# Slot results stored in slot order, and gathered by the combining pass

## The chip, the cores and the metric

The kernel runs on one core of a Trainium2 chip. The metric is the device time of one execution in microseconds (us), as the median of the runs.

## The reference

The input x is 16 sequences of 256 tokens with 128 channels, 4096 tokens in all. Two layers follow one another. The change lies in layer 0, in the feed-forward part, a mixture of experts:

```python
h = _layernorm(x, ln2_g, ln2_b).reshape(B * S, D)
logits = h @ gate_w + gate_b                       # 8 experts
topv, topi = jax.lax.top_k(logits, 2)
gw = jax.nn.softmax(topv, axis=-1)
ew = jnp.sum(jax.nn.one_hot(topi, E, dtype=h.dtype) * gw[..., None], axis=1)
hid = jax.nn.relu(jnp.einsum('td,edf->etf', h, W1) + b1[:, None, :])
out_e = jnp.einsum('etf,efd->etd', hid, W2) + b2[:, None, :]
moe = jnp.einsum('etd,te->td', out_e, ew)
return x + moe.reshape(B, S, D)
```

The hidden width is 512. Outside it the layer computes `x = x + s * silu(that)`, where s is the result of a recurrent branch, and then a layer norm for layer 1.

## The kernel before

The program is a row of phases; each is left by all engines together, with a DRAIN on each engine and a clearing of semaphores. The phases are setup, pre0, attention 0, `phase_moe`, `phase_combine`, pre1, attention 1 and ffn1. Only `phase_moe` and `phase_combine` are touched.

**Routing** (`phase_moe`, mostly on VectorE, DVE). For each token the two best experts are found. Each of the 8192 (token, choice) pairs gets a place: the pairs are laid out by expert, each expert's list rounded up to whole slots of 128 rows, 72 slots in all. `at_i` holds each pair's place, as an integer. Matches against the places, summed by matmuls, turn this round: for each row of each slot the pair that lies there (`pair`), the token whose row is to be fetched (`token_i`), and the row of `y_scr` to which the result goes (`to_i`, which is out of bounds for an empty row, so that nothing is written). Row 2t + k of `y_scr` belongs to token t's choice k. The semaphore `indexed` (L1447) releases the gathers.

**The slot loop.** Each slot's 128 rows pass through one expert. For slot j:

- GpSimd (POOL) gathers the 128 rows of 512 B from `hn_scr` in HBM into `blk[j % 6]`, by one indirect DMA (L1368), up to six slots ahead.
- TensorE (PE) turns the block (L1528), ScalarE (ACT) moves it out (L1470), PE multiplies by the 512 columns of W1 (L1537, tiles p_ha and p_hd), ACT and DVE take two chunks each out with bias and relu (L1477, L1458), PE multiplies by W2 (L1548 for the bias, L1551), and ACT copies the result to `y_out[j % 6]` (L1484, semaphore `y_ready`).
- PE's order is turn(j + 1), hidden(j), output(j - 1).
- SyncE (SP) fetches the expert's W1, 256 KB, into one of three buffers `w1_now` (L1350). It loads the expert's number into a register first. Fetch j waits for hidden(j - 3) to be done with the buffer.
- POOL scatters `y_out` to `y_scr`, by an indirect DMA of 128 rows (L1374). In POOL's program gather(j + 6) stands ahead of scatter(j). The semaphores `sent` tell ACT that a `y_out` is free again.

**The combining pass** (`phase_combine`). Tokens are taken in 8 groups of 512, four tiles of 128. SP loads both rows of each token of a group in one plain DMA of 512 KB into `both[g % 2]` (L1607); ACT weighs them by the gates (L1664), DVE adds (L1622, L1623), ACT takes a tanh (L1675), DVE updates x and takes its statistics (L1629 to L1640), POOL raises the variance to the power -1/2 (`pow`, L1613), and DVE writes the normed rows (L1646). DVE's order is update(g), add(g + 1), norm(g). ACT's order is weigh(g + 1), tanh(g).

Of the kernel before, what the change touches and what calls it, by code (L numbers as in the profile page):

```python
# [20 lines left out]
F32 = mybir.dt.float32  # L21
BF16 = mybir.dt.bfloat16
I32 = mybir.dt.int32
ALU = mybir.AluOpType
# [9 lines left out]
NT = 4  # L34
# [73 lines left out]
class Shared:  # L108
# [13 lines left out]
    def sb(self, ctx, name, shape, dt=F32):  # L122
        return ctx.enter_context(self.nc.sbuf_tensor(self.name(name), shape, dt))
# [15 lines left out]
def build(nc, x, vecs, b1v, mats, w1, w2, b2, gate_w, rows, gate_b, w4, consts, more, out):  # L139
    with ExitStack() as top:  # L140
        S = Shared(nc)
        T = x.shape[0]
        S.NG, S.NSEQ, S.NTILE, S.out = T // GROUP, T // L, T // TILE, out


        S.q_scr = [nc.dram_tensor(f"q_scratch{l}", [SLOTS, DK, H, T], BF16).ap() for l in range(2)]
        S.k_scr = [nc.dram_tensor(f"k_scratch{l}", [SLOTS, DK, H, T], BF16).ap() for l in range(2)]


        S.hn_scr = nc.dram_tensor("hn_scratch", [T, D], F32).ap()  # L150
        S.w1_dram = w1
        S.y_scr = nc.dram_tensor("y_scratch", [2 * T, D], F32).ap()
        S.x_all = S.sb(top, "x_all", [P, S.NTILE, D])
        S.y_all = S.sb(top, "y_all", [P, S.NTILE, D])
        S.s_all = S.sb(top, "s_all", [P, S.NTILE, D])
        S.v_all = S.sb(top, "v_all", [P, S.NTILE, H, VW])


        S.ks = [S.sb(top, f"ks{u}", [P, H, L], BF16) for u in range(2)]
        S.qs = [S.sb(top, f"qs{u}", [P, H, L], BF16) for u in range(2)]  # L160

        S.vec = S.sb(top, "vec", [P, NVEC])
        S.b1c = S.sb(top, "b1c", [P, E * FC])
        S.mat = S.sb(top, "mat", [P, len(MATS), D])
        S.row = S.sb(top, "row", [P, len(ROWS_BC), D])
        S.gb_row = S.sb(top, "gb_row", [P, E])
        cst = S.sb(top, "cst", [P, 2, P])
        S.ident, S.center = (cst[:, i, :] for i in range(2))
        S.ident_b = S.sb(top, "ident_b", [P, P], BF16)
        S.m_half = S.sb(top, "m_half", [P, 8])  # L170
        S.eps_c = S.sb(top, "eps_c", [P, 1])
        S.quarter = S.sb(top, "quarter", [P, 1])
        S.one = S.sb(top, "one", [P, 1])
        S.hb_r = S.sb(top, "hb_r", [P, 1])
        S.hb_i = S.sb(top, "hb_i", [P, 1])
        S.c4 = S.sb(top, "c4", [P, 1])

        S.wgu_t = S.sb(top, "wgu_t", [P, 2, I2])
        S.wd_t = S.sb(top, "wd_t", [P, 3, D])
        S.stats_ready = S.sem("stats_ready")  # L180
        S.x_in, S.w_in, S.w4_in, S.moe_in = (
            S.sem(n) for n in ("x_in", "w_in", "w4_in", "moe_in"))


        with ExitStack() as layer0:
            S.rows = S.sb(layer0, "rows", [P, S.NTILE, ROW])
            S.gw_sb = S.sb(layer0, "gw_sb", [P, E])
            S.gcol = S.sb(layer0, "gcol", [P, E])
            S.gshift = S.sb(layer0, "gshift", [P, E])
            S.b2_parts = S.sb(layer0, "b2_parts", [3, E, D], BF16)  # L190
            S.ones_b = S.sb(layer0, "ones_b", [P, P], BF16)
            S.before_b = S.sb(layer0, "before_b", [P, P], BF16)
            S.more = S.sb(layer0, "more", [P, NMORE])
            S.wo_g, S.xbias_g = S.sb(layer0, "wo_g", [P, ROW]), S.sb(layer0, "xbias_g", [P, E])
            S.logits = S.sb(layer0, "logits", [P, S.NTILE, E])
            S.gates = S.sb(layer0, "gates", [P, 2, S.NTILE])
            S.w2_sb = S.sb(layer0, "w2", [P, E, FC, D])


            with nc.cleanup_on_exit():  # L200
                phase_setup(S, x, vecs, b1v, mats, w1, w2, b2, gate_w, rows, gate_b, w4, cst, consts, more)
            with nc.cleanup_on_exit():
                phase_pre0(S)
            with nc.cleanup_on_exit():
                phase_attention(S, 0)
            with nc.cleanup_on_exit():
                phase_moe(S)
            with nc.cleanup_on_exit():
                phase_combine(S)
        with nc.cleanup_on_exit():  # L210
            phase_pre1(S)
        with nc.cleanup_on_exit():
            phase_attention(S, 1)
        with nc.cleanup_on_exit():
            phase_ffn1(S)
# [1051 lines left out]
def phase_moe(S):  # L1267
# [4 lines left out]
    with ExitStack() as ctx:  # L1272
# [10 lines left out]
        above = sb("above", [P, N, E])  # L1283
        nb, ends, start, one8 = sb("nb", [P, E]), sb("ends", [P, E]), sb("start", [P, E]), sb("one8", [P, E])
        place, picked = sb("place", [P, N, E]), [sb(f"picked{k}", [P, N, E]) for k in range(2)]
        at, at_i = sb("at", [P, 2, N]), sb("at_i", [P, 2, N], I32)
        lo_i, hi_i = sb("lo_i", [P, 2, N], I32), sb("hi_i", [P, 2, N], I32)
        lo, hi = sb("lo", [P, 2, N]), sb("hi", [P, 2, N])
        by_row = S.y_all[:].bitcast(BF16).rearrange("p n (k c) -> p (n k) c", c=P)
        by_slot = sb("by_slot", [P, 2 * N, 2, NSLOT], BF16)  # L1290
        passed = sb("passed", [P, NSLOT, E])
        slot_e, slot_e_i = sb("slot_e", [P, NSLOT]), sb("slot_e_i", [P, NSLOT], I32)
        block_of, pair, empty = sb("block_of", [P, NSLOT]), sb("pair", [P, NSLOT]), sb("empty", [P, NSLOT])
        pair_i, token_i, to_i = (sb(n, [P, NSLOT], I32) for n in ("pair_i", "token_i", "to_i"))

        U = 6
        blk = [sb(f"blk{i}", [P, D]) for i in range(U)]
# [46 lines left out]
        @block.sync  # L1344
        def _(sp):
            def fetch(j, r, nth):
                e = expert(sp, j)
                if nth is not None:
                    sp.wait_ge(h_full, nth)
                sp.dma_start(w1_now[r % 3][:], S.w1_dram[:, bass.ds(e, 1), :].rearrange("p o f -> p (o f)")  # L1350
                             ).then_inc(w1_in[r % 3], 16)

            sp.wait_ge(listed, 1)
            for r in range(U):
                fetch(r, r, r - 2 if r >= 3 else None)
            with sp.Fori(1, ROUNDS) as round_:
                for r in range(U):
                    j = round_ * U + r
                    fetch(j, r, j - 2)

        @block.gpsimd
        def _(pool):
            last_token, last_row = pool.to_reg(S.hn_scr.shape[0] - 1), pool.to_reg(S.y_scr.shape[0] - 1)

            def gather(j):
                if j >= U:
                    pool.wait_ge(turned, j - U + 1)
                pool.indirect_dma_start(  # L1368
                    blk[j % U][:], None, S.hn_scr, bass.IndirectOffsetOnAxis(ap=token_i[:, j:j + 1], axis=0),
                    bounds_check=last_token, oob_is_err=False).then_inc(blk_in[j % U], 16)  # L1370

            def scatter(j):
                pool.wait_ge(y_ready, j + 1)
                pool.indirect_dma_start(  # L1374
                    S.y_scr, bass.IndirectOffsetOnAxis(ap=to_i[:, j:j + 1], axis=0), y_out[j % U][:], None,
                    bounds_check=last_row, oob_is_err=False).then_inc(sent[j % U], 16)

            pool.wait_ge(indexed, 1)
            for j in range(U):
                gather(j)  # L1380
            for j in range(NSLOT):
                if j + U < NSLOT:
                    gather(j + U)
                scatter(j)
            for r in range(U):
                pool.wait_ge(sent[r], 16 * ROUNDS)

        @block.vector
        def _(dve):
# [50 lines left out]
            dve.wait_ge(spread, 1)  # L1440
            st.link(dve.tensor_scalar(block_of[:], p_list[:, 1, :], float(2 * P), -float(2 * P), ALU.mult, ALU.add))
            st.link(dve.tensor_tensor(pair[:], block_of[:], p_list[:, 0, :], ALU.add))
            st.mark(dve.tensor_scalar(empty[:], pair[:], 0.0, float(4 * P * N), ALU.is_lt, ALU.mult))
            st.link(dve.tensor_scalar(pair_i[:], pair[:], 0.0, None, ALU.max))
            st.mark(dve.tensor_scalar(token_i[:], pair_i[:], 1, None, ALU.logical_shift_right))
            st.link(dve.tensor_tensor(to_i[:], pair[:], empty[:], ALU.add))
            dve.sem_inc(indexed, 1)  # L1447

            dve.wait_ge(exp_ready, 1)
            st.link(dve.tensor_scalar(den[:], ex[:], 1.0, None, ALU.add))  # L1450
# [131 lines left out]
def phase_combine(S):  # L1582
# [4 lines left out]
    with ExitStack() as ctx:  # L1587
# [9 lines left out]
        both_weighed, acc_ready, tanh_ready, var_ready, rstd_ready, normed = (  # L1597
            sem(n) for n in ("both_weighed", "acc_ready", "tanh_ready", "var_ready", "rstd_ready", "normed"))
        block = ctx.enter_context(nc.Block())
        y_v = S.y_scr.rearrange("(t p k) c -> p t k c", p=P, k=2)  # L1600

        @block.sync
        def _(sp):
            for g in range(NG):
                if g >= 2:
                    sp.wait_ge(acc_ready, g - 1)
                sp.dma_start(both[g % 2][:], y_v[:, g * NT:(g + 1) * NT]).then_inc(both_in[g % 2], 16)  # L1607

        @block.gpsimd
        def _(pool):  # L1610
            for g in range(NG):
                pool.wait_ge(var_ready, g + 1)
                pool.tensor_tensor(rstd[:], ve[:], S.m_half[:, 0:NT], ALU.pow).then_inc(rstd_ready, 1)  # L1613

# [43 lines left out]
        def _(act):  # L1658
            def weigh(g):
                u = g % 2  # L1660
                act.wait_ge(both_in[u], 16 * (g // 2) + 16)
                for n in range(NT):
                    for k in range(2):
                        last = act.activation(both[u][:, n, k, :], both[u][:, n, k, :], ACT.Copy,  # L1664
# [502 lines left out]
```

## Time and profile before

| | |
|---|---|
| median of 3 runs | 1283.62 us (1283.3 to 1284.9) |
| time of the profiled execution | 1286.37 us |
| its span in the trace | 1284.6 us |
| slot loop, first to last bias matmul | 500.8 to 682.6 us |
| combining pass, first load to last normed tile | 691.3 to 749.6 us |
| busy: PE, DVE, ACT, POOL | 909.3, 893.9, 607.6, 424.2 us |

The span is what the trace covers of the profiled execution, whose own time is 1.8 us longer. Starts in the rows are us from the span's start.

### The profile page before, as it was taken

Reading aid. Unit: us, or ns where it says so; the run is one execution under the profiler, and the core shown is the slowest. Engines: PE = TensorE matmul, PEld = TensorE weight load, DVE = VectorE, ACT = ScalarE, POOL = GpSimd, SP = SyncE. Lnnn points to the kernel's source line nnn. Section 1 sums busy time; section 2 is a strip of 40 time slices with the busy share of each in tenths; the row PEclk is TensorE's granted clock in tenths of the full one; section 3 lists DMA queues with packets and bytes.
Section 4 is the critical chain, followed back from the end, with each engine's and each line's share of the span. In section 5 each row is a group of like instructions: output and inputs, shape, how many; then the busy total and the mean of one; then the engine's idle time right before and its main releaser. Section 6 shows DMA issues by size and latency. Waiting matters only on the chain. (4 is left out here: it accounts for less than half of the span.)

```text
span 1284.6 us, 25820 instructions
## 1 busy us (share of the span) xinstructions
PE 909.3 (71%) x6984; PEld 590.5 (46%) x6985; DVE 893.9 (70%) x1961; ACT 607.6 (47%) x1243; POOL 424.2 (33%) x662
## 2 busy tenths in 40 slices
PE   1566739999999336999992035439999999566663
PEld 1243415555555115888872023215555555234443
DVE  8689857888888494222222947757888887399984
ACT  1376726666666202554543436626666666212221
POOL 5255312333333104777772210001111111144441
PEclk9988759999999756999996568759999999788887
DMA  5033242233231003544452204462232231000000
GB/s 196 18 119 126 98 83 52 59 65 69 59 69 40 9 1 104 162 148 146 145 145 69 82 1 147 159 136 52 51 61 52 51 63 26 1 9 8 16 17 17
DMA packets 109344, 94.11 MB, mean 73 GB/s; under 512 B 8546, under 2 KB 96229, under 8 KB 109174
## 3 DMA queue, kind: packets, MB, share of 16 engines
q1 hardware_dynamic: 103680, 83.30, 24.9%
q0 software_dynamic: 4608, 8.93, 2.4%
q10 hardware_dynamic: 1014, 1.39, 0.3%
q8 instruction: 18, 0.29, 0.1%
q14 instruction: 24, 0.20, 0.1%
HBM read 59.24 MB, written 34.08 MB: 73 GB/s over the span
## 5 line engine op out<-in xcount | busy, mean ns | idle before, releaser
L1070 DVE TENSOR_REDUCE neg_max<-bank 128x2 f32<-128x512 f32 x512 | 331.6, 687 | 79.9 <-PE bank L1183 79.4
L1160 ACT ACTIVATE pr<-score 128x512 f32<-128x512 f32 x512 | 278.2, 596 | 155.5 <-PE score L1223 155.3
L1183 PE MATMUL bank<-ks,qs 96*128 96x256 bf16 x1024 | 167.2, 284 | 24.9 <-DMA qs<-q_scratch 24.9
L1223 PE MATMUL score<-qs,ks 128*128 128x256 bf16 x1024 | 159.6, 278 | 4.5 <-DMA qs<-max_rows 2.2
L1237 PE MATMUL p_o<-pr,vs 128*9 128x256 f32 x2048 | 159.6, 384 | 0.4 <-ACT pr L1160 0.4
L1458 DVE TENSOR_SCALAR hid<-p_hd,b1c 128x128 f32<-128x128 f32 x144 | 43.9, 347 | 146.1 <-PE p_hd L1537 146.1
L1223 PEld LDWEIGHTS score<-qs,ks 128*128 128x128 bf16 x1024 | 79.1, 98 | 125.7 <-ACT pr L1160 85.4
L1183 PEld LDWEIGHTS bank<-ks,qs 96*128 96x128 bf16 x1024 | 99.2, 100 | 47.0 <-issue 25.9
L1015 POOL TENSOR_TENSOR max_parts<-neg_max,one 128x16 bf16<-128x16 f32 x64 | 13.8, 215 | 316.1 <-DVE neg_max L1070 316.1
L1368 POOL DMA_INDIRECT blk<-hn_scratch,token_i x72 | 73.9, 1026 | 77.7 <-DVEq L1447 56.1
L1551 PE MATMUL p_y<-w,hid 128*128 x576 | 83.9, 289 | 0.0
L1374 POOL DMA_INDIRECT y_scratch<-y_out,to_i x72 | 72.9, 1012 | 25.5 <-issue 19.0
L1551 PEld LDWEIGHTS p_y<-w,hid 128*128 128x128 f32 x576 | 70.2, 192 | 4.8
L1477 ACT ACTIVATE hid<-p_ha,b1c 128x128 f32<-128x128 f32 x144 | 45.0, 363 | 43.4 <-PE p_hd L1537 43.4
L1470 ACT ACTIVATE h_t<-p_t,vec 128x128 f32<-128x128 f32 x72 | 33.1, 460 | 61.7 <-PE p_t L1528 60.4
L2063 PE MATMUL p_gate<-wgu_t,xq_t 128*128 128x352 f32 x64 | 33.5, 662 | 34.1 <-DVE hg L1950 27.9
L1834 PE MATMUL p_x<-cst,xn 128*128 128x128 f32 x32 | 7.6, 385 | 67.4 <-POOL xn L1725 67.4
L1237 PEld LDWEIGHTS p_o<-pr,vs 128*9 128x9 f32 x2048 | 31.3, 88 | 43.6 <-issue 27.6
L1537 PE MATMUL p_ha<-h_t,w_now 128*128 128x128 f32 x288 | 48.2, 291 | 0.7
L1537 PE MATMUL p_hd<-h_t,w_now 128*128 128x128 f32 x288 | 44.8, 279 | 0.0
L2022 ACT ACTIVATE th<-p_gate 128x704 f32<-128x704 f32 x16 | 12.1, 757 | 68.0 <-PE p_gate L2063 68.0
L1153 ACT COPY o_raw<-p_o 128x512 f32<-128x512 f32 x64 | 37.7, 589 | 5.9 <-PE p_o L1237 5.3
(278 smaller groups left out, 1752.9 us busy)
## 6 DMA issues: line engine op xcount, KB each, us to landing
w_now<-w_dram SPq DMA_DIRECT2D x72, 256.0 KB
ks<-k_scratch SPq DMA_DIRECT2D x64, 192.0 KB, 3.4
qs<-q_scratch SPq DMA_DIRECT2D x64, 192.0 KB, 3.8
k_scratch<-parts SPq DMA_DIRECT2D x16, 384.0 KB, 2.7
q_scratch<-parts SPq DMA_DIRECT2D x16, 384.0 KB, 2.6
k_scratch<-parts SPq DMA_DIRECT2D x16, 256.0 KB, 2.2
q_scratch<-parts SPq DMA_DIRECT2D x16, 256.0 KB, 2.4
both<-y_scratch SPq DMA_DIRECT2D x8, 512.0 KB, 3.7
```

The lines of the kernel that those rows point to most:

```text
L1070: dve.tensor_reduce(neg_max[:, i // HALF, :, i % HALF:i % HALF + 1], bk[:].rearrange("p (q t) -> p q t", t=L), AX.X, ALU.max, negate=True) ...
L1153: act.copy(o_raw[:, two, :], p_o[:, two, :]).then_inc(o_moved, 1)
L1160: act.activation(pr[s % N_PR][:, 2 * k:2 * k + 2, :], score[k][:], ACT.Exp, scale=SCALE).then_inc(exp_done, 1)
L1183: last = pe.matmul(bk[:, qt * L:(qt + 1) * L], qs[u][0:MAX_ROW, i, qt * P:(qt + 1) * P], ks[u][0:MAX_ROW, i, :], start=True, stop=True)
L1223: last = pe.matmul(score[k][:, j, :], ks[u][:, h, kt * P:(kt + 1) * P], qs[u][:, h, :], start=True, stop=True)
L1237: last = pe.matmul(p_o[32 * j:32 * j + VW, hg, :], vs[u][:, kt, hg * JT + j, :], pr[s % N_PR][:, j, :], start=kt == 0, stop=kt == 1)
L1368: pool.indirect_dma_start(blk[j % U][:], None, S.hn_scr, bass.IndirectOffsetOnAxis(ap=token_i[:, j:j + 1], axis=0), bounds_check=last_toke ...
L1374: pool.indirect_dma_start(S.y_scr, bass.IndirectOffsetOnAxis(ap=to_i[:, j:j + 1], axis=0), y_out[j % U][:], None, bounds_check=last_row, o ...
L1458: last = dve.tensor_scalar(hid[r % 2][:, f, :], part(r, f), S.b1c[:, bass.ds(e * FC + f, 1)], 0.0, ALU.add, ALU.max)
L1477: last = act.activation(hid[r % 2][:, f, :], part(r, f), ACT.Relu, bias=S.b1c[:, bass.ds(e * FC + f, 1)])
L1537: last = pe.matmul(part(r, f), w1_now[r % 3][:, f * P:(f + 1) * P], h2_t[r % 2][:], start=True, stop=True)
L1551: last = pe.matmul(dst, hid[r % 2][:, f, :], S.w2_sb[:, bass.ds(e, 1), f, :].rearrange("p o c -> p (o c)"), start=False, stop=f == FC - 1)
```

## The change

`y_scr` gets a row for each row of each slot (9216), in slot order. A slot's result leaves by a plain DMA, which SP issues three slots behind the weight fetch. POOL's program in `phase_moe` keeps the gathers alone. `to_i` and `empty` are gone, and `at_i`, which routing computes anyway, is kept for the combining pass. There POOL fetches the rows by indirect DMAs, one for each tile and choice: eight of 128 rows of 512 B for each group. SP has no part in the pass any more. The gathers of group g + 2 stand ahead of pow(g) in POOL's program.

```diff
-        S.y_scr = nc.dram_tensor("y_scratch", [2 * T, D], F32).ap()
+        S.y_scr = nc.dram_tensor("y_scratch", [NSLOT * SLOT, D], F32).ap()
...
+            BEHIND = 3
+
+            def store(j, r):
+                sp.wait_ge(y_ready, j + 1)
+                sp.dma_start(S.y_scr[bass.ds(j * SLOT, SLOT), :], y_out[r][:]).then_inc(sent[r], 16)
+
             sp.wait_ge(listed, 1)
             for r in range(U):
                 fetch(r, r, r - 2 if r >= 3 else None)
+                if r >= BEHIND:
+                    store(r - BEHIND, r - BEHIND)
             with sp.Fori(1, ROUNDS) as round_:
                 for r in range(U):
                     j = round_ * U + r
                     fetch(j, r, j - 2)
+                    store(j - BEHIND, (r - BEHIND) % U)
+            for r in range(U - BEHIND, U):
+                store(NSLOT - U + r, r)
+            for r in range(U):
+                sp.wait_ge(sent[r], 16 * ROUNDS)
...
-            def scatter(j):
-                pool.wait_ge(y_ready, j + 1)
-                pool.indirect_dma_start(
-                    S.y_scr, bass.IndirectOffsetOnAxis(ap=to_i[:, j:j + 1], axis=0), y_out[j % U][:], None,
-                    bounds_check=last_row, oob_is_err=False).then_inc(sent[j % U], 16)
-
             pool.wait_ge(indexed, 1)
-            for j in range(U):
+            for j in range(NSLOT):
                 gather(j)
-            for j in range(NSLOT):
-                if j + U < NSLOT:
-                    gather(j + U)
-                scatter(j)
-            for r in range(U):
-                pool.wait_ge(sent[r], 16 * ROUNDS)
...
-            st.mark(dve.tensor_scalar(empty[:], pair[:], 0.0, float(4 * P * N), ALU.is_lt, ALU.mult))
             st.link(dve.tensor_scalar(pair_i[:], pair[:], 0.0, None, ALU.max))
-            st.mark(dve.tensor_scalar(token_i[:], pair_i[:], 1, None, ALU.logical_shift_right))
-            st.link(dve.tensor_tensor(to_i[:], pair[:], empty[:], ALU.add))
-            dve.sem_inc(indexed, 1)
+            dve.tensor_scalar(token_i[:], pair_i[:], 1, None, ALU.logical_shift_right).then_inc(indexed, 1)
...
-        y_v = S.y_scr.rearrange("(t p k) c -> p t k c", p=P, k=2)
-
-        @block.sync
-        def _(sp):
-            for g in range(NG):
-                if g >= 2:
-                    sp.wait_ge(acc_ready, g - 1)
-                sp.dma_start(both[g % 2][:], y_v[:, g * NT:(g + 1) * NT]).then_inc(both_in[g % 2], 16)
 
         @block.gpsimd
         def _(pool):
+            last_row = pool.to_reg(S.y_scr.shape[0] - 1)
+
+            def gather(g):
+                if g >= 2:
+                    pool.wait_ge(acc_ready, g - 1)
+                for n in range(NT):
+                    for k in range(2):
+                        pool.indirect_dma_start(
+                            both[g % 2][:, n, k, :], None, S.y_scr,
+                            bass.IndirectOffsetOnAxis(ap=S.at_i[:, k, g * NT + n:g * NT + n + 1], axis=0),
+                            bounds_check=last_row, oob_is_err=False).then_inc(both_in[g % 2], 16)
+
+            gather(0)
+            gather(1)
             for g in range(NG):
+                if g + 2 < NG:
+                    gather(g + 2)
                 pool.wait_ge(var_ready, g + 1)
                 pool.tensor_tensor(rstd[:], ve[:], S.m_half[:, 0:NT], ALU.pow).then_inc(rstd_ready, 1)
...
-                act.wait_ge(both_in[u], 16 * (g // 2) + 16)
+                act.wait_ge(both_in[u], 16 * 2 * NT * (g // 2 + 1))
```

## Rows read from the trace of the kernel before

**Rows 1.** The head of the page: the span of the profiled execution.
```profile
span 1284.6 us, 25820 instructions
```
**Rows 2.** Engines' busy time by stretch: slot loop, then combining pass.
```profile
core 0: us, PE busy (x) PEld busy (x) DVE busy (x) ACT busy (x) POOL busy (x), PEclk, DMA share, GB/s
620.00:680.00 60.00, 55.57 (x404) 47.78 (x404) 13.96 (x46) 29.55 (x90) 46.26 (x46) 1.00 0.49 141
...
690.00:740.00 50.00, 0.00 (x0) 0.00 (x0) 38.59 (x115) 23.54 (x71) 8.30 (x6) 0.50 0.26 84
```
**Rows 3.** Groups of instructions, 510 to 670 us: busy, mean ns; idle before.
```profile
L1368 POOL DMA_INDIRECT blk<-hn_scratch,token_i x61 | 62.5, 1025 | 18.6 <-issue 18.0 <-PE p_t L1528 0.6
L1374 POOL DMA_INDIRECT y_scratch<-y_out,to_i x60 | 60.9, 1015 | 18.4 <-issue 16.9 <-ACT y_out L1484 1.5
```
**Rows 4.** Timeline of PE's weight loads (start, duration), weights of hidden.
```profile
520.47 0.53 PEld L1537 LDWEIGHTS p_ha<-h_t,w_now 128*128 128x128 f32 x4
...
522.71 0.53 PEld L1537 LDWEIGHTS p_ha<-h_t,w_now 128*128 128x128 f32 x4
...
529.46 0.53 PEld L1537 LDWEIGHTS p_ha<-h_t,w_now 128*128 128x128 f32 x4
```
**Rows 5.** The bias matmul's line; waits of 531 to 683 us (total, times, longest).
```profile
L1548 PE MATMUL p_y<-b_parts,ones_b x72: 222/225/282, 500.8 to 682.6; 3*128 x72
...
PEld p_t L1528 <- DMA blk<-hn_scratch,token_i: 11.2, 21, 1.8
```
**Rows 6.** Timeline: SP's weight fetches, and the copy of a slot's result.
```profile
491.17 0.37 SPq L1350 DMA_DIRECT2D w_now<-w_dram  x1
...
492.32 0.35 SPq L1350 DMA_DIRECT2D w_now<-w_dram  x1
...
515.07 4.82 SPq L1350 DMA_DIRECT2D w_now<-w_dram  x3
...
516.25 0.27 ACT L1484 COPY y_out<-p_y 128x128 f32<-128x128 f32 x1 [0.60 <-PE p_y L1551]
```
**Rows 7.** DMA issues: count, KB each, median us to landing.
```profile
k_scratch<-parts SPq DMA_DIRECT2D x16, 256.0 KB, 2.2
...
both<-y_scratch SPq DMA_DIRECT2D x8, 512.0 KB, 3.7
...
blk<-hn_scratch,token_i POOLq DMA_INDIRECT x72, 2.8
```
**Rows 8.** Timeline: the end of routing and the first gathers.
```profile
491.02 0.23 DVE L1446 TENSOR_TENSOR to_i<-pair,empty 128x72 int32<-128x72 f32 x1
...
491.60 1.29 POOL L1368 DMA_INDIRECT blk<-hn_scratch,token_i  x1 [56.09 <-DVEq L1447]
...
493.20 1.00 POOL L1368 DMA_INDIRECT blk<-hn_scratch,token_i  x1 [0.31 <-issue]
494.51 1.00 POOL L1368 DMA_INDIRECT blk<-hn_scratch,token_i  x1 [0.30 <-issue]
```
**Rows 9.** The exit of phase_moe on POOL (ns min/median/max, start).
```profile
L1272 POOLq DRAIN  x1: 3480/3480/3480, 687.0 to 687.0; - x1
```
**Rows 10.** Timeline of the combining pass.
```profile
691.32 7.99 SPq L1607 DMA_DIRECT2D both<-y_scratch  x3
...
733.99 2.44 ACT L1664 ACTIVATE both<-both,gates 128x128 f32<-128x128 f32 x8 [3.19 <-DMA both<-y_scratch]
...
735.08 1.38 POOL L1613 TENSOR_TENSOR rstd<-ve,m_half 128x4 f32<-128x4 f32 x1 [4.81 <-DVE ve L1640]
...
741.26 1.38 POOL L1613 TENSOR_TENSOR rstd<-ve,m_half 128x4 f32<-128x4 f32 x1 [4.81 <-DVE ve L1640]
...
747.45 1.01 POOL L1613 TENSOR_TENSOR rstd<-ve,m_half 128x4 f32<-128x4 f32 x1 [4.81 <-DVE ve L1640]
...
748.49 1.12 DVE L1646 TENSOR_SCALAR y_all<-x_all,mv,rstd 128x128 f32<-128x128 f32 x4 [1.12 <-POOL rstd L1613]
```
**Rows 11.** Groups of POOL instructions in ffn1, tiles of 128x512.
```profile
L1929 POOL TENSOR_TENSOR o<-z,x_all 128x512 f32<-128x512 f32 x8 | 18.1, 2257 | 59.6 <-DVE z L1966 59.6
...
L259 POOL TENSOR_TENSOR xw<-xw,xm 128x512 f32<-128x512 f32 x8 | 10.2, 1273 | 43.7 <-DVE xm L250 43.7
```

More of the change, by code:

```diff
@@ L196, in build @@
             S.gates = S.sb(layer0, "gates", [P, 2, S.NTILE])
+            S.at_i = S.sb(layer0, "at_i", [P, 2, S.NTILE], I32)
             S.w2_sb = S.sb(layer0, "w2", [P, E, FC, D])
@@ L1285, in phase_moe @@
         place, picked = sb("place", [P, N, E]), [sb(f"picked{k}", [P, N, E]) for k in range(2)]
-        at, at_i = sb("at", [P, 2, N]), sb("at_i", [P, 2, N], I32)
+        at, at_i = sb("at", [P, 2, N]), S.at_i
         lo_i, hi_i = sb("lo_i", [P, 2, N], I32), sb("hi_i", [P, 2, N], I32)
@@ L1292, in phase_moe @@
         slot_e, slot_e_i = sb("slot_e", [P, NSLOT]), sb("slot_e_i", [P, NSLOT], I32)
-        block_of, pair, empty = sb("block_of", [P, NSLOT]), sb("pair", [P, NSLOT]), sb("empty", [P, NSLOT])
-        pair_i, token_i, to_i = (sb(n, [P, NSLOT], I32) for n in ("pair_i", "token_i", "to_i"))
+        block_of, pair = sb("block_of", [P, NSLOT]), sb("pair", [P, NSLOT])
+        pair_i, token_i = (sb(n, [P, NSLOT], I32) for n in ("pair_i", "token_i"))
         U = 6
@@ L1359, in _ @@
                     fetch(j, r, j - 2)
+                    store(j - BEHIND, (r - BEHIND) % U)
[3 more added lines that the diff above has]
+                sp.wait_ge(sent[r], 16 * ROUNDS)
         @block.gpsimd
         def _(pool):
-            last_token, last_row = pool.to_reg(S.hn_scr.shape[0] - 1), pool.to_reg(S.y_scr.shape[0] - 1)
+            last_token = pool.to_reg(S.hn_scr.shape[0] - 1)
             def gather(j):
```

## The prediction

> **What bounds the kernel now.** I read the page first, for the span [rows 1]; it is the profiled execution's, whose own time is 1286.4, and the unprofiled median is 1283.6. The sum below is made against the span and added to the median, since only differences enter. The engines' busy time by stretch comes next [rows 2]. It shows two stages the change touches. In the slot loop (about 500 to 685 us) POOL is busy 46.3 of 60 us and PE 55.6 of 60. In the combining pass (691 to 750 us) DVE is busy 38.6 of 50 and POOL only 8.3. The groups of the slot loop explain the first: POOL spends 1.025 us on each gather and 1.015 on each scatter, and before nearly each stands 0.3 us put down to issue [rows 3]. That is 1.025 + 0.3 + 1.015 + 0.3 = 2.64 us a slot if it never pauses. The loop's 72 slots take 181.8 us from first to last bias matmul, 71 steps of 2.56 [rows 5]. PE alone needs less: where the data are there, the weight loads of p_ha follow one another at 520.47, 522.71 and, three slots later, 529.46, so 2.247 a slot [rows 4]. This lasts as long as the six blocks fetched ahead last; from 531 us on PE's weight queue waits 21 times for blk, 11.2 us in all [rows 5]. So the slot loop is bound by POOL, because each gather queues behind a scatter.
>
> **The slot loop, part by part.** The 72 scatters leave POOL. What remains there is 1.33 us a slot against 2.247, so POOL no longer sets the pace, and blocks come six slots ahead. The least step is then PE's own: 71 x (2.56 - 2.247) = 22.2 us gained.
>
> The stores go to SP, ahead of the next weight fetch. SP's order becomes fetch(j), store(j-3), fetch(j+1). Fetch(j+1) used to wait for hidden(j-2) only; now it also queues behind the store's wait for y_ready(j-3), and hidden(j+1) on PE waits for that fetch. In the unstalled stretch the fetch goes out at 515.07, and y_out of the slot before is copied at 516.25 + 0.27 = 516.52, 1.45 later [rows 6]. Then: 0.2 from the copy to the store's issue (an estimate: to_i ends at 491.25 and the gather that it releases, through one more instruction, starts 0.35 later [rows 8]), 0.35 for the store, 0.75 for loading the expert number (two unhindered fetches start 1.15 apart, of which 0.37 is the DMA instruction; I round down) [rows 6], together 2.75. So the fetch starts at 517.82, and its weights are wanted at 520.47 [rows 4]: 2.65 us for 256 KB. The trace gives no landing for this fetch. From below: a 256 KB write lands in 2.2. From above: the 512 KB read of both takes 3.7 [rows 7]. At 2.2 nothing is late and the step stays 2.247. At 3.7 the fetch is 1.05 late, and since it closes a cycle of three slots each costs 0.35: 2.60 a slot, no gain at all. I take 2.7, nearer the row of equal size, and 0.15 for address arithmetic in the loop and the store ahead of it: 0.20 late over three slots, 2.32 a slot. Gain 71 x (2.56 - 2.32) = **17.0 us** (ends -3 and 22.2). The stores' bytes move now already, as scatters, so I add nothing for them; ACT waits for sent only six slots later.
>
> **Routing.** Two small DVE instructions leave the chain ahead of the first gather (the last, to_i, takes 0.23 [rows 8]), of which one overlapped: 0.4 us gained, between 0 and 0.5.
>
> **The end of the slot loop.** After the last scatter has landed POOL spends 3.48 us in a DRAIN that ends at 690.5, and only then is the phase left [rows 9]. With the change POOL is done some six slots before the end, so its DRAIN lies under PE's work. The last plain store starts about when the last scatter did. Gain **3.6 us**; if the DRAIN is tied to something else, 0.
>
> **The combining pass.** Eight plain loads of 512 KB, issued by an otherwise idle SP, become 64 indirect loads of 64 KB on POOL. With nothing else in the way they follow at 493.20 and 494.51, 1.302 us apart over six [rows 8]: 0.30 of gap and 1.00 of work. A group of eight is 10.4 us. The pass now takes 6.18 a group (pow at 735.08 and 741.26 [rows 10]). So POOL becomes the bound. In POOL's order the eight gathers of group g+2 stand ahead of pow(g), and pow(g) is what norm(g) on DVE waits for, with update(g+1) behind it; gather(g+2) itself waits for the sum of group g, which is long there. From a start at 691.5 (SP's first load is at 691.32 [rows 10]): 63 x 1.302 = 82.0 to the last gather, plus five pow (groups 0 to 4) of 1.38 + 0.3 = 8.4 in between [rows 10]: it starts at 781.9 and lands 2.8 later [rows 7], at 784.7. From the last weighing to the end is 733.99 to 748.49 + 1.12 = 749.61, 15.6 [rows 10]; 0.3 less, since norm(5) is past by then. End at 800.0, **50.4 us** later.
>
> Two terms lack a row of their own. While POOL issues groups 2 to 7 DVE works. Pow takes 1.38 beside DVE and 1.01 alone [rows 10]; a POOL add of 128x512 takes 1.27 in one place and 2.26 in another [rows 11]; a gather beside two DVE instructions took 1.29 against 1.00 [rows 8]. From below 0, from above all of DVE's time, 38.6/50 x 6.18 = 4.8 us a group over six groups, 29 us. Gathers in the slot loop hardly grow beside DVE (1.025 [rows 3]), so I take near the lower end: **4 us**. The Trainium skill, "SBUF — State Buffer", Who interferes with whom, says that a DVE instruction in a two-port mode keeps GpSimd from writing descriptors for its whole length, and that tensor_tensor was not seen to stall them. Here only the four tensor_scalar of norm would count, 1.12 us a group, 6.7 in place of 4; the sum would end at 1322. And the DRAIN of 3.48 after indirect DMAs may stand at the end of this pass, after pow(7) at 747.45 + 1.01, where DVE ends 1.15 later: 3.48 - 1.15 = **2.3 us** lost, or 0 [rows 9, 10].
>
> **Sum.** -17.0 - 0.4 - 3.6 + 50.4 + 4 + 2.3 = +35.7 us. Span 1320.3; median 1283.6 + 35.7 = **1319.3**.
>
> **Rivals.** (a) Late weights: the new wait for y_ready in SP's queue takes the place of the wait for blocks; at a landing of 3.7 the slot loop gains nothing. +52.7, 1336. For it: the margin of 2.65 us is thin. Against: the fetch is half of both. 12 in 100. (b) The port: DVE holds POOL out of descriptor writing for all of its time, 29 in place of 4: +60.7, 1344. For it [rows 11], against it [rows 3]. The skill's page named above calls the port lock exclusive, which is the rule behind this case. 7 in 100. (c) The 0.30 before each gather vanishes when gathers follow into eight tiles of one group: 64 x 0.3 = 19 less, +16.5, 1300. Against: it stands before every one of six in a row. 4 in 100. (d) The other side: faster than before. With the other terms at their best (-22.2 - 0.4 - 3.6, no DRAIN, no contention: -26.2) the pass may cost no more than 26, so 64 gathers must be 24.4 us cheaper, 0.92 us apart. That is less than one gather's busy time with no gap at all, so it needs a faster kind of gather on POOL than any of the 72 seen. 2 in 100. (e) The slot loop is not bound by POOL, and removing scatters changes nothing there: same time as (a), against it the waits for blk [rows 5]. 2 in 100.
>
> **How the numbers follow.** The forecast itself has 73 in 100: from 22.2 gained, no contention, no last DRAIN (+24.2, 1308) to a step of 2.45 with 9 of contention (-7.8 - 4.0 + 50.4 + 9 + 2.3 = +49.9, 1333). That alone leaves out 27 in 100, so the range goes up to (a) and (e): 1308 to 1337, with (b) above it and (c) and (d) below, 13 in 100 outside. This kernel's runs can tell a change of some 0.2% (2.6 us) from none. Slower 0.97, same 0.01, faster 0.02.
>
> **What would show it.** Right: p_ha every 2.25 to 2.35 us throughout the slot loop, with no wait for blk; if PE waits in it, it is on w_now. 64 gathers about 1.3 us apart, the combining pass near 113 us (58.3 + 50.4 + 4), ACT waiting for both, POOL near full there, and pow directly behind each group of eight. The start of the combining pass about 3.6 us closer to the last y_out. Wrong: a slot step over 2.5 (a); gathers of 1.6 us or more beside DVE (b); gathers under 1.1 apart (c, d).

## The result, and the profile after

The changed kernel takes 1325.2 us in the median, before 1283.5 beside it: ratio 1.0321, 95% interval 1.0309 to 1.0332. One of its nine runs took 4226.0 us where the other eight took 1322.9 to 1327.4, and the ratio leaves it out. It is slower, as forecast, by 41.7 us where 35.7 were forecast, inside the range of 1308 to 1337. The profiled execution has a span of 1321.6 us against 1284.6 [rows 1]. Only 37.0 us part the spans, since pre0, which the change does not touch, took 4.7 us less in this profile. Over all ten traces of this study pre0 ends between 170.2 and 174.9 us, so sums are made phase by phase.

The clearing of semaphores at the end of each phase is the yardstick. The first two rows give the start of each clear in us, in order, from the end of setup to the end of ffn1 (read from one line of each phase exit), and the last two the lengths of the phases between them.

```
before  36.3  174.9  437.9  690.8  750.0  848.7  1105.4  1284.1
after   36.3  170.2  433.9  674.7  788.0  885.6  1142.1  1321.2
phase     pre0  attn0    moe  combine   pre1   attn1    ffn1
before   138.6  263.0  252.9     59.2   98.7   256.7   178.7
after    133.9  263.7  240.8    113.3   97.6   256.5   179.1
```

The slot loop's phase gives 12.1 us back and the combining pass's costs 54.1; the other phases move by under 1.2 each, apart from pre0.

Busy time of the engines in the changed kernel, first in the slot loop, then in the combining pass (columns as in [rows 2]):

```profile
500.00:665.00 165.00, 156.94 (x1204) 138.47 (x1203) 40.63 (x134) 84.61 (x268) 61.73 (x63) 1.00 0.56 159
676.00:784.00 108.00, 0.00 (x0) 0.00 (x0) 48.14 (x144) 23.81 (x72) 75.59 (x72) 0.50 0.15 39
```

POOL is down to 61.7 of 165 us in the slot loop, and fills most of a pass in which it had 8.3 of 50. The lines that answer to [rows 3, 5, 9], with ns min/median/max and first and last start:

```profile
L1547 PE MATMUL p_y<-b_parts,ones_b x72: 222/224/283, 496.6 to 670.9; 3*128 x72
...
L1609 POOL DMA_INDIRECT both<-y_scratch,at_i x64: 991/1000/1378, 675.9 to 765.9; - x64
...
L1273 POOLq DRAIN  x1: 7167/7167/7167, 651.3 to 651.3; - x1
...
L1586 POOLq DRAIN  x1: 6353/6353/6353, 781.4 to 781.4; - x1
```

The slot loop now takes 174.3 us for its 71 steps, 2.455 a step against 2.56; the gathers of the pass spread over 90 us; and each of the two phases ends with a DRAIN of 6 to 7 us on POOL, the first long over when PE is done, the second on the path.

Timeline of POOL and DVE for one group of the combining pass:

```profile
749.42 0.69 DVE L1638 TENSOR_TENSOR x_all<-x_all,zg 128x512 f32<-128x512 f32 x1
749.97 1.02 POOL L1609 DMA_INDIRECT both<-y_scratch,at_i  x1 [0.31 <-issue]
...
751.29 0.99 POOL L1609 DMA_INDIRECT both<-y_scratch,at_i  x1 [0.30 <-issue]
...
752.27 0.69 DVE L1630 TENSOR_TENSOR acc<-acc,both 128x512 f32<-128x512 f32 x1
752.59 1.24 POOL L1609 DMA_INDIRECT both<-y_scratch,at_i  x1 [0.30 <-issue]
754.13 1.00 POOL L1609 DMA_INDIRECT both<-y_scratch,at_i  x1 [0.30 <-issue]
755.16 1.04 POOL L1620 TENSOR_TENSOR rstd<-ve,m_half 128x4 f32<-128x4 f32 x1
756.24 1.30 DVE L1653 TENSOR_SCALAR y_all<-x_all,mv,rstd 128x128 f32<-128x128 f32 x4 [3.27 <-POOL rstd L1620]
756.39 1.12 POOL L1609 DMA_INDIRECT both<-y_scratch,at_i  x1 [0.19 <-issue]
```

Gather follows gather with the same 0.30 between them as in [rows 3, 8], pow comes right behind the eighth, and DVE waits 3.27 us for it. Two of the waits of 655 to 815 us, the pass's longest and that for pow (total, times, longest):

```profile
ACT both L1671 <- DMA both<-y_scratch,at_i: 75.7, 8, 15.1
...
DVE y_all L1653 <- POOL rstd L1620: 20.3, 8, 3.3
```

In the slot loop the waits for blk are gone, and PE waits ahead of hidden. The longest of these waits from 500 to 665 us:

```profile
PEld p_ha L1536 <- issue: 9.6, 21, 1.0
PE p_ha L1536 <- DMA w_now<-w_dram: 3.9, 9, 1.2
```

The profile puts most of it down to issue; the experiments below show that it was the weights. Timeline in the same stretch: the copy of y_out, SP's stores (L1358) and weight fetches (L1351), and weights that come late:

```profile
508.07 0.27 ACT L1483 COPY y_out<-p_y 128x128 f32<-128x128 f32 x1 [0.52 <-PE p_y L1550]
508.50 0.37 SPq L1358 DMA_DIRECT2D y_scratch<-y_out  x1
...
509.74 0.34 SPq L1351 DMA_DIRECT2D w_now<-w_dram  x1
510.12 0.53 PEld L1536 LDWEIGHTS p_ha<-h_t,w_now 128*128 128x128 f32 x4
...
512.81 0.52 PEld L1536 LDWEIGHTS p_ha<-h_t,w_now 128*128 128x128 f32 x4 [0.41 <-issue]
...
517.94 0.36 SPq L1358 DMA_DIRECT2D y_scratch<-y_out  x1
519.67 0.34 SPq L1351 DMA_DIRECT2D w_now<-w_dram  x1
```

The weights fetched at 509.74 are due at 510.12 + 2.25 = 512.37 and used at 512.81. Further on, three bias matmuls, three slots apart each, and the fetch that SP issues at a turn of its loop:

```profile
523.81 0.22 PE L1547 MATMUL p_y<-b_parts,ones_b 3*128 x1
...
530.92 0.22 PE L1547 MATMUL p_y<-b_parts,ones_b 3*128 x1
...
534.33 0.34 SPq L1351 DMA_DIRECT2D w_now<-w_dram  x1
...
538.60 0.22 PE L1547 MATMUL p_y<-b_parts,ones_b 3*128 x1
```

Without a turn the three slots take 7.11 us, with the turn 7.68.

### The profile page after: what moved, and what is told of

It is laid out like the page before. It is cut to its first block and busy times, and to the rows that moved or that the text cites. A ratio compares the mean times of both kernels' runs of the same rounds, so it can differ in the third digit from the quotient of the medians.

```text
span 1321.6 us, 26005 instructions
## 1 busy us (share of the span) xinstructions
PE 903.3 (68%) x6984; PEld 586.3 (44%) x6985; DVE 895.2 (68%) x1959; ACT 605.0 (46%) x1243; POOL 414.8 (31%) x654
## 5 line engine op out<-in xcount | busy, mean ns | idle before, releaser
L1609 POOL DMA_INDIRECT both<-y_scratch,at_i x64 | 67.0, 1047 | 42.1 <-PEq L1586 23.5
L1841 PEld LDWEIGHTS p_x<-cst,xn 128*128 128x128 f32 x32 | 5.6, 195 | 117.7 <-POOL xn L1732 117.4
L1671 ACT ACTIVATE both<-both,gates 128x128 f32<-128x128 f32 x64 | 19.5, 387 | 75.7 <-DMA both<-y_scratch,at_i 75.7
```

The lines of the kernel that those rows point to most:

```text
L1609: pool.indirect_dma_start(both[g % 2][:, n, k, :], None, S.y_scr, bass.IndirectOffsetOnAxis(ap=S.at_i[:, k, g * NT + n:g * NT + n + 1], ax ...
```

## The experiments

Times are medians. Beside the experiments the kernel before takes 1282.9 us, beside the changed kernel it took 1283.5, so a difference across the two can be off by some 0.6 us.

**The slot loop alone.** The changed `phase_moe`, with the plain loads of before. The diff is against the combining pass of before; the pass adds up the wrong rows.

```diff
-        y_v = S.y_scr.rearrange("(t p k) c -> p t k c", p=P, k=2)
+        y_v = S.y_scr[0:2 * P * S.NTILE, :].rearrange("(t p k) c -> p t k c", p=P, k=2)
```

> The change to the slot loop alone: gathers only on POOL, plain stores in slot order from SP. The combining pass is that of before, with plain loads of the first 8192 rows, so it adds up the wrong rows; its work is otherwise unchanged. Theory (the two parts add up, each as read from the two traces: slot loop 7.5 us shorter, its exit some 4.4 shorter): about 12 us faster than before, 1271.5, with the step of the slot loop at 2.45 us as in the changed kernel. Rival (the loop gains only because the pass behind it starts otherwise, or the plain load after plain stores is slower): within 3 us of before.

Measured: 1273.1 us, ratio 0.9927 (0.9910 to 0.9944). The phase takes 241.5 us in its trace, 11.4 less than before, the combining phase 59.2 as before. The gain of the slot loop is its own; the median shows 9.8 us of it.

**The combining pass alone.** The slot loop of before; routing computes row 2t + k into `row_i`. The second half of the diff is against the changed kernel.

```diff
+            for k in range(2):
+                st.mark(dve.tensor_scalar(S.row_i[:, k, :], const("blocks", N), 2.0,
+                                          S.more[:, MORE["code"] + k:MORE["code"] + k + 1], ALU.mult, ALU.add))
...
-                            bass.IndirectOffsetOnAxis(ap=S.at_i[:, k, g * NT + n:g * NT + n + 1], axis=0),
+                            bass.IndirectOffsetOnAxis(ap=S.row_i[:, k, g * NT + n:g * NT + n + 1], axis=0),
```

> The change to the combining pass alone: slot loop and scatters of before, rows 2t + k of the scratch fetched by 64 indirect loads at places that routing computes with two small instructions. Theory (POOL's issue bounds the pass): about 54 us slower than before, 1337.5; gathers 1.30 us apart, the pass near 107 us to the last normed tile, and a POOL DRAIN of about 6.3 us at its exit, which starts after the last pow and so costs 4 us. Rival (the rows in slot order are what makes the loads late): well under 50 us slower.

Measured: 1339.0 us, ratio 1.0438 (1.0418 to 1.0459). The combining phase takes 113.4 us, as in the changed kernel (113.3), and `phase_moe` 253.6 as before (252.9). Phase by phase the two parts add up; the medians less well (-0.7% and +4.4% against +3.2%), and that difference of some 5 us I cannot place; pre0 alone differs by as much between traces. Where the rows lie does not matter: these rows are in token order, and the gathers cost the same.

**Stores one slot later.**

```diff
-            BEHIND = 3
+            BEHIND = 4
```

> The changed kernel with one number changed: SP stores the slot four behind its fetch in place of three, whose y_ready has long come. Theory (the store's wait stands ahead of the weight fetch, and weights come late): no wait for w_now on PE, the step of the slot loop falls from 2.46 to about 2.25, 9 to 14 us off the time, near 1314. Rival (something else stretches the step, as the traffic of plain stores or the loop's turn): 1325, as the changed kernel.

Measured: 1309.9 us, ratio to before 1.0212 (1.0195 to 1.0229), 15.2 us under the changed kernel. The line of the bias matmul:

```profile
L1547 PE MATMUL p_y<-b_parts,ones_b x72: 224/224/283, 496.6 to 656.9; 3*128 x72
```

That is 160.3 us for 71 steps, 2.258 each, with the same bytes stored as before; the loop even moves more GB/s (172 against 159). So the place of the store's wait in SP's queue cost the changed kernel 14.0 us. Neither the traffic nor the turn of SP's loop costs anything by itself: both are still there, and three slots with a turn take 6.74 us like three without. Of PE's waits for weights from 500 to 655 us two are left, beside the line shown one of 0.9 on PEld, both in one late fetch:

```profile
PE p_ha L1536 <- DMA w_now<-w_dram: 0.7, 1, 0.7
```

**Half the gathers.** The row of the second choice is left out, so the result is wrong.

```diff
-                    for k in range(2):
+                    for k in range(1):
                         pool.indirect_dma_start(
...
-                    for k in range(2):
-                        last = act.activation(both[u][:, n, k, :], both[u][:, n, k, :], ACT.Copy,
+                    for k in (1, 0):
+                        last = act.activation(both[u][:, n, k, :], both[u][:, n, 0, :], ACT.Copy,
```

> The changed kernel with 32 indirect loads in the combining pass in place of 64: the row of the second choice is not fetched, and both weighings read the first choice's. Theory (each gather costs 1.30 us of POOL and POOL bounds the pass): POOL needs 4 x 1.30 + 0.96 = 6.2 us a group, as much as DVE's chain before (6.18), so the pass falls by 40 to 47 us and the time to about 1281; the DRAIN at its exit halves to 3.2 us, as it goes with the number of indirect DMAs (0.1 each). Rival (latency of the gathers or the order on ACT and DVE bounds the pass): less than 25 us off, over 1300.

Measured: 1287.8 us, 37.3 under the changed kernel, less than the 40 to 47 that were expected. The combining phase falls from 113.3 to 75.9. It doesn't reach 59.2, since POOL and DVE, now about equally loaded, wait for each other in turn (POOL waits 1.5 us for DVE's variance in every other group). The DRAIN takes 3.74 us instead of 6.35. Without the 1.1 that it first waits for pow, these are 2.64 for 32 gathers and 5.25 for 64: 0.082 us for each.

**An early DRAIN.**

```diff
                     gather(g + 2)
+                if g == NG - 2:
+                    pool.drain()
```

> The changed kernel with one DRAIN of POOL written into the combining pass, between pow(5) and pow(6), where POOL idles 7.2 us. Theory (a DRAIN after indirect DMAs takes 0.082 us for each since the last DRAIN, whenever it comes): the early one takes 5 to 6.5 us inside that idle time, the one at the exit falls from 6.35 to 1.1 us, and 4 us come off, about 1321. Rival (the exit costs its 6 us however often POOL was drained): the same time, or up to 2 us more.

Measured: 1321.4 us, ratio to before 1.0292 (1.0278 to 1.0306), 3.8 us under the changed kernel. The record of the early one runs from 770.5 to 780.3, but the last gather and pow(5), which ends at 773.98 + 1.05 = 775.03, come ahead of it, so 5.3 us are its own. It is over before pow(6) starts at 782.3. At the exit, with no gather since, 1.11 us are left, the wait for pow. The line of the DRAIN at the exit, then that of the early one:

```profile
L1586 POOLq DRAIN  x1: 1109/1109/1109, 788.5 to 788.5; - x1
...
L1620 POOLq DRAIN  x1: 9835/9835/9835, 770.5 to 770.5; - x1
```

**Both repairs.** `BEHIND = 4` and the early DRAIN.

> The changed kernel with both repairs: stores four slots behind the weight fetch, and the early DRAIN. Theory (the two places are independent): 1309.9 less 4, about 1306. Rival: they interact, and it stays at 1310.

Measured: 1307.7 us, ratio 1.0184 (1.0168 to 1.0200), the best form of the change, and still 1.8% slower than before. `phase_moe` takes 227.2 us, the combining phase 108.9. Of the early DRAIN's 4 us the median shows 2.2; the phase shows them all (113.3 to 108.9).

**The early DRAIN in the kernel before.**

```diff
                     gather(j + U)
+                if j == NSLOT - U:
+                    pool.drain()
                 scatter(j)
```

> The kernel before with one DRAIN of POOL written behind its last gather, six slots before the end of the slot loop. Theory (POOL has 0.9 us of slack in each of the last six slots, since only scatters are left, and the DRAIN of 3.48 us at the exit covers some 42 indirect DMAs): the early DRAIN takes about 3 to 6 us without holding PE up, the one at the exit falls below 1 us, and 2 to 3 us come off, 1281. Rival (the scatters behind it come late and ACT waits for y_out, or the exit waits for them): no gain, or up to 2 us more.

Measured: 1283.5 us, ratio 1.0002 (0.9992 to 1.0012): no gain. The DRAIN at the exit falls from 3.48 to 0.54 us, but the early one lasts to 676.5, the six scatters behind it then run back to back, and the last starts at 683.6, 4.2 us after the last bias matmul where it was 1.9. There was no slack: what left the exit came back ahead of it. The 0.54 us stand behind six scatters, which is again near 0.082 us for each.

**Half the rows.** The diff leaves out that the other 64 partitions of both buffers are set to zero once; half the rows are missing from the result.

```diff
-                            both[g % 2][:, n, k, :], None, S.y_scr,
-                            bass.IndirectOffsetOnAxis(ap=S.at_i[:, k, g * NT + n:g * NT + n + 1], axis=0),
+                            both[g % 2][0:P // 2, n, k, :], None, S.y_scr,
+                            bass.IndirectOffsetOnAxis(ap=S.at_i[0:P // 2, k, g * NT + n:g * NT + n + 1], axis=0),
```

> The changed kernel with all 64 indirect loads of the combining pass, but each of 64 rows (partitions 0 to 63) in place of 128; the upper half of both is set to zero once. Theory (POOL's 1.00 us is descriptors written row by row): the busy time of a gather falls to 0.5 to 0.6 us, the gathers come 0.85 us apart, and the pass is 25 to 30 us shorter, about 1297. Rival (the 1.00 us is a fixed cost of an instruction): gathers 1.25 to 1.30 apart and the time at 1320 to 1325.

Measured: 1322.8 us, ratio to before 1.0300, so 2.4 us under the changed kernel. The theory fell. The line of the gathers:

```profile
L1610 POOL DMA_INDIRECT both<-y_scratch,at_i x64: 932/950/1293, 679.6 to 766.5; - x64
```

Half the rows take 0.95 us instead of 1.00. Between 64 and 128 rows the cost is that of an instruction, not of its rows, and the DRAIN behind the pass is as long as before, 6.36 us. This also settles what half the gathers left open, as they moved half the bytes too: with half the bytes and all 64 gathers only 2.4 us go. The Trainium skill, "DMA: Bandwidth & Descriptors", Anatomy of one DMA, calls the time of descriptor generation small and says that many can be emitted before more of them shows; for the step from 64 to 128 rows this run agrees, with 0.05 us. The fixed 0.95 us of POOL is not small in this pass, and there the measurement decides.

No version with the right result that beats the kernel before came out of this. The change takes 72 indirect DMAs out of the slot loop and puts 64 into the combining pass.

## Why the prediction was right, and where a step missed

- **POOL bounds the slot loop, and PE's floor is 2.247.** Right. With `BEHIND = 4` every step of the loop is 2.25 us apart from its two ends and one stall of 1 us.
- **The new wait on SP makes weights late.** Right as a mechanism, and shown by moving the store one slot. Its size is the term that missed: 17.0 us of gain forecast, 7.5 measured. I took a step of 2.32, it is 2.455. The landing was nearly right (2.8, between my bounds of 2.2 and 3.7). But from the store's issue to the fetch's it is 1.24 us where I had 0.35 + 0.75 = 1.10; from the fetch's issue to the use of its weights 3.07 where I had 2.85; together with 0.16 from the copy's end that is 4.47 us, against 4.03 to be had (508.34 to 512.37), 0.44 late over three slots, or 2.39 a slot. And once in six slots SP's loop turns, and store to fetch takes 1.62 to 1.73 (517.94 to 519.67) in place of about 1.2. From the 12th to the 60th bias matmul three slots without a turn take 7.07 us in the mean and three with one 7.66, against 3 x 2.247 = 6.74: 0.33 and 0.92 late, together 1.25 in six slots, which is 2.455 a slot as measured. The forecast had 0.20 late in every three. So nearly half of the lateness comes with the turn, which had no term of its own; that the turn causes it is read from where the long stretches stand, no run takes the turn away alone. I had allowed 0.15 us for the loop and the store in one sum over three slots, and where a chain has no slack each tenth left out comes back as time. Rival (a) named this mechanism; it stopped short of no gain at all, as the landing was 2.8 and not 3.7.
- **Routing.** 0.4 forecast; from the clear to the first bias matmul it is 62.7 us in place of 62.9, 0.2.
- **The exit of the slot loop.** 3.6 forecast. From the last bias matmul to the clear it takes 3.8 us in place of 8.2, 4.4 gained. POOL's DRAIN is hidden under PE, as forecast.
- **The combining pass bound by POOL's issue.** Right, and the largest term. From first gather to the end of the last norm it takes 675.95 to 783.55, 107.6 us against 58.3: 49.3 more, where 50.4 + 4 were forecast. The last gather starts 90.0 after the first: 63 x 1.302 = 82.0, five pow that each add 0.96 (754.13 to 756.39 is 2.26, less 1.30; 4.8 in all, forecast 8.4, since nearly no gap stands ahead of pow and 0.19 behind), and 3.2 for gathers lengthened beside DVE (forecast 4). Entry into the pass costs 0.7 more than before (1.25 us from the clear to the first gather, against 0.5), of which 0.2 stood in the forecast.
- **Contention.** Near the lower end, so rival (b) falls: the gathers' mean is 1.047 us (67.0 us busy in 64) against 1.00, 3.0 in all. What counts is the DVE instruction that is running when a gather starts. If it has two inputs, the gather is longer by what that instruction has left, less 0.13 us: 752.59 with 0.37 us of L1630 left takes 1.24, 749.97 with 0.14 us of L1638 left takes 1.02, and the longest is this one, with 0.50 left:

```profile
690.07 0.69 DVE L1629 TENSOR_TENSOR acc<-rows,both 128x512 f32<-128x512 f32 x1 [19.54 <-ACT both L1671]
690.26 1.38 POOL L1609 DMA_INDIRECT both<-y_scratch,at_i  x1 [0.30 <-issue]
```

The same holds in the traces of the combining pass alone, `BEHIND = 4` and half the rows. A two-input instruction that begins with the gather or during it adds nothing: at 748.67, beside L1637, a gather takes 1.00. Gathers started inside a two-input instruction make up 2.5 of the 3.0 us, and those beside norm (1.07 to 1.13 each) the rest. The Trainium skill, "SBUF — State Buffer", Who interferes with whom, would have had norm, if it ran in a two-port mode, block descriptor writing for its whole 1.12 us a group; here it cost at most 0.13 a group, and the measurement decides. The same section of the Trainium skill says that a DVE instruction with two SBUF inputs contends with a GpSimd one that reads SBUF, and the gathers beside two-input instructions fit that; which of a gather's accesses waits, no run isolates.
- **The DRAIN at the end of the pass.** Forecast 2.3; the exit costs 4.1 more than before (783.55 to 788.0, against 749.61 to 750.0). It is 6.35 us, as it goes with the number of indirect DMAs, where I carried 3.48 over as a fixed price.
- **The sum.** Off by 6.0 us: the slot loop by +9.5, the last DRAIN by +1.8, the pass by -4.9, entry by +0.5, exit of the loop by -0.8, routing by +0.2: +6.3, so 42.0 in the phases that changed, beside 41.7 in the medians. The pass came out cheaper than forecast, mostly on pow (3.6) and contention (0.8), and by luck this covered about half of the error in the loop; the step of the loop alone would have left the forecast 9.5 too low.
- Rivals (c), (d) and (e) did not occur: the gap of 0.30 stands before the gathers, and the loop gained.

## What to carry to other kernels

Count an indirect DMA as an instruction of its issuing engine (1.25 us each here with its gap for 64 rows, 1.30 for 128), and ask first whether a change lowers their number or only moves them. In the slot loop, partly hidden under PE, 72 scatters cost 181.8 - 160.3 = 21.5 us, 0.30 each; in a pass that had no bound on POOL 64 gathers cost 49.3, 0.77 each. When a wait is put into a queue, write down what stands behind it and how much slack that has; a slack of tenths is none, and one more slot of distance (`BEHIND = 4`) gave back 14 us. A cleanup at a phase's end that runs behind one engine's last instruction belongs where that engine idles, and gains nothing where it doesn't.

## What the runs showed of the hardware that I had not expected

A DRAIN on POOL behind indirect DMAs takes 0.082 us for each of them, whatever their rows: 5.25 us for 64, 2.64 for 32, and 5.9 for 72 once the last of these is issued (7.17 from 651.3, with the last gather until 652.5). It need not wait for the phase's end. In the kernel before it takes only 3.48 us behind 144 of them, so at this price some 100 must have been settled earlier; where is open. The busy time of an indirect DMA hardly depends on its rows: 0.95 us for 64, 1.00 for 128. And it grows by what a two-input DVE instruction already running has left beyond 0.13 us, up to 0.38 us in the changed kernel, but not for one that begins later.
